# A fused attention and mixture-of-experts block: expert choice spread over steps, one row of query taps moved to ScalarE

**Trace summary.** The page is one execution under the profiler, slowest core; times in us unless marked ns, Lnnn a source line. Parts: engine busy times, 40 slices in busy tenths (PEclk is TensorE's granted clock), DMA queues, the critical chain, the costliest instruction groups (busy, mean ns, idle before and its releaser), DMA issues.

```text
span 390.4 us, 7845 instructions
## 1 busy us (share of the span) xinstructions
PE 308.2 (79%) x2169; PEld 226.1 (58%) x2169; DVE 256.2 (66%) x946; ACT 213.3 (55%) x672; POOL 174.4 (45%) x331
## 2 busy tenths in 40 slices
PE   2749889799999999897988879952119999999900
PEld 1528646565656666465655556531009999999900
DVE  0999755677778888966989767775512444444337
ACT  1048664588878888755876658730014555555500
POOL 4025500534345555523586464776630555544520
PEclk9969896999999999988999889975558999999965
DMA  7897864365543212112221220111124989894137
GB/s 210 202 321 255 277 243 122 112 193 170 168 130 88 62 50 64 32 40 64 63 56 41 67 74 9 34 30 35 36 77 108 314 261 315 272 317 141 42 122 221
DMA packets 61542, 53.09 MB, mean 136 GB/s; under 512 B 8159, under 2 KB 50063, under 8 KB 61327
## 3 DMA queue, kind: packets, MB, share of 16 engines
q1 hardware_dynamic: 56814, 46.70, 39.7%
q0 software_dynamic: 2304, 4.74, 3.6%
q10 hardware_dynamic: 2384, 1.18, 1.1%
HBM read 34.63 MB, written 16.81 MB: 132 GB/s over the span
## 4 chain that ended last, share of the span: by engine, by line
PE 51%; DVE 16%; ACT 9%; POOL 7%; DMA 7%; issue 6%; SPq 2%; DVEq 0%; ACTq 0%; POOLq 0%
PE bank L1425 9%; PE bank L1417 9%; PE bank L1237 8%; PE bank L1304 5%; POOL xs_d L481 4%; DVE room L956 4%; ACT p L722 3%; PE bank L1256 3%; PE bank L1236 2%; PE bank L1243 2%; PE bank L1327 2%; ACT room L704 2%; PE bank L1345 2%; PE bank L1286 2%; DMA histb<-in_histb 2%
## 5 line engine op out<-in xcount | busy, mean ns | idle before, releaser
L722 ACT ACTIVATE p<-bank,room 128x128 f32<-128x128 f32 x256 | 73.1, 371 | 16.0 <-DVE room L959 14.6
L1237 PE MATMUL bank<-eh_all,pre 128*128 128x512 f32 x128 | 67.8, 613 | 0.0
L837 ACT ACTIVATE room<-bank,b 128x154 f32<-128x154 f32 x128 | 39.3, 390 | 43.5 <-PE bank L1417 43.5
L693 POOL DMA_INDIRECT ys_d<-eh_all,dest x40 | 38.3, 957 | 49.4 <-DVE eh_all L1142 48.8
L956 DVE TENSOR_REDUCE room<-bank 128x4 f32<-128x512 f32 x64 | 44.1, 689 | 16.6 <-PE bank L1237 16.1
L716 ACT ACTIVATE pT<-bank 128x512 f32<-128x512 f32 x64 | 38.3, 599 | 29.4 <-PE bank L1243 28.2
L1243 PEld LDWEIGHTS bank<-ident,p 128*128 128x128 f32 x256 | 32.3, 142 | 34.5 <-issue 31.8
L1417 PE MATMUL bank<-room,w1r 128*128 128x154 f32 (+1 forms) x256 | 40.0, 300 | 0.0
L1425 PE MATMUL bank<-room,w2r 128*128 128x154 f32 x256 | 39.0, 295 | 0.1
L1243 PE MATMUL bank<-ident,p 128*128 128x128 f32 x256 | 38.6, 273 | 0.0
L1417 PEld LDWEIGHTS bank<-room,w1r 128*128 128x128 f32 x256 | 35.9, 195 | 0.1
(11 more groups left out here) (211 smaller groups left out, 627.7 us busy)
## 6 DMA issues: line engine op xcount, KB each, us to landing
w1r<-in_w SPq DMA_DIRECT2D x32, 256.0 KB, 4.3
w2r<-in_w SPq DMA_DIRECT2D x32, 256.0 KB, 3.8
kd<-pre SPq DMA_DIRECT2D x12, 256.0 KB, 3.5
eh_all<-kd SPq DMA_DIRECT2D x64, 48.0 KB
pre<-qd SPq DMA_DIRECT2D x64, 48.0 KB
xs_d<-in_c_bg SPq DMA_DIRECT2D x1, 2580.0 KB, 11.2
x<-xs_d SPq DMA_DIRECT2D x40, 64.5 KB, 2.6
ys_d<-zeros SPq DMA_DIRECT2D x8, 256.0 KB, 3.1
```

What stands on the lines that cost most here:

```text
L693: pool.indirect_dma_start(ys_d, bass.IndirectOffsetOnAxis(ap=dest[:, g:g + 1], axis=0), yrow[g % RING], None).then_inc(st_ys[g % RING], 16)
L722: ins = act.activation(p[hg % 2][:, hh, :], bank[2 + hg % 2][:, hh * T:(hh + 1) * T], ACT.Exp, bias=nm[u][:, h:h + 1])
L837: ins = act.activation(he[u % 2][:, c, :], bank[2 * (u % 2) + c // 2][:, (c % 2) * CAP:(c % 2 + 1) * CAP], ACT.Gelu, bias=b1[:, e, c:c + 1])
L1237: pe.matmul(bank[2 + hg % 2][:], qs[u][:, hg, :], kbd[u][:, :, hg, :], start=False, stop=True).then_inc(s["c_conv"], 1)
```

**Old kernel.**

- median of 3 runs: 392.06 us (391.56 to 395.09)
- the profiled execution: its time, and span of its instructions: 392.22 us, 390.4 us
- mean granted TensorE clock: 0.892
- causal stage with its tail: about 96 to 289 us
- expert stage: about 290 to 390 us
- busy share of the span: PE, VectorE (DVE), ScalarE (ACT), GpSimd (POOL): 79%, 66%, 55%, 45%
- GpSimd indirect DMA issue to xs_d (L481): 1026 ns each
- ScalarE exponential of 128x128 (L722), and its four of a step in the chain: 371 ns, 0.95 us
- copies oT4 (ACT L741) in the chain, start: 152.60, 164.73, 178.75, 215.63, 229.68, 241.87 us
- first four transposes of the expert stage in the chain, start: 290.14, 291.10, 292.02, 292.94 us

**Task.**

```python
def attention(x, ctx, ...):                  # x is layer-normalised
    q, k, v = heads(x @ Wq), heads(x @ Wk), heads(x @ Wv)
    attn = einsum('bhqd,bhkd->bhqk', q, k) * scale
    eh = gelu(ln(ctx @ hist_W + hist_b)); aw = softmax(gelu(eh @ ctx_W1 + b1) @ ctx_W2 + b2, axis=1)
    cc = sum(eh * aw, axis=1)
    kernels = softmax((gelu(ln(cc @ kg_W1 + kg_b1)) @ kg_W2 + kg_b2).reshape(B, H, 9))
    attn = conv3x3_per_head(where(mask, 0, attn), kernels)   # one 3x3 kernel for each batch and head
    p = softmax(where(mask, -inf, attn))
    return (p @ v) @ proj_W + proj_b

def experts(x, ...):                         # E = 32 experts, K = 2, F = 512, capacity 154
    probs = softmax(xt @ gate_w + gate_b)
    top_w, top_i = top_k(probs, 2)           # place of a token in its expert: running count over all tokens
    he = gelu(xe @ w1 + b1); ye = he @ w2 + b2
    return sum over the 2 choices of ye * top_w / sum(top_w), dropped where the place is past capacity

x = x + tanh(g_xattn) * attention(layernorm(x))
x = x + tanh(g_ffn) * experts(layernorm(x))
```

**Modification.**

`choose` is cut into six parts and `place` into three, which two tables put one by one into steps (for the groups of the last batches several parts stay together). The second choice's masking moves to the end of the first. The first row of weighted queries is made by ScalarE three batches ahead, in step 3, for batches 3 to 15; VectorE keeps the other two rows. The scatters of batches 0 to 7 and of 9 come one batch later; the running counts of batches 8 to 11 move from GpSimd to VectorE. The first four tiles of the expert stage are transposed into four PSUM banks instead of one.

```diff
-CHOICE = [(8, 9), (12, 13), (14, 15), (16, 16), (18, 18), (20, 20)]
-PLACE = [(10, 2), (14, 2), (16, 2), (17, 2), (18, 3), (20, 3)]
-SCATTER = {10: (0,), 11: (1,), 12: (2,), 13: (3,), 14: (4, 5), 15: (6, 7), 16: (8, 9), 17: (10, 11), 19: (12, 13), 21: (14, 15)}
+CHOOSE_AT = {(8, 1): (0, (0,)), (8, 2): (0, (1,)), (8, 3): (0, (2,)), (9, 0): (0, (3,)), (9, 1): (0, (4,)), (9, 2): (0, (5,)),
+             (12, 1): (1, (0,)), (12, 2): (1, (1,)), (12, 3): (1, (2,)), (13, 0): (1, (3,)), (13, 1): (1, (4,)), (13, 2): (1, (5,)),
+             (14, 3): (2, (0,)), (15, 0): (2, (1,)), (15, 1): (2, (2,)), (15, 2): (2, (3,)), (15, 3): (2, (4,)), (16, 0): (2, (5,)),
+             (16, 3): (3, (0, 1, 2)), (17, 0): (3, (3, 4, 5)), (18, 1): (4, (0, 1, 2)), (18, 2): (4, (3, 4, 5)),
+             (20, 1): (5, (0, 1, 2, 3, 4, 5))}
+PLACE_AT = {(10, 2): (0, (0,)), (10, 3): (0, (1,)), (11, 0): (0, (2,)), (14, 2): (1, (0,)), (14, 3): (1, (1,)), (15, 0): (1, (2,)),
+            (16, 2): (2, (0, 1, 2)), (17, 2): (3, (0, 1, 2)), (18, 3): (4, (0, 1, 2)), (20, 3): (5, (0, 1, 2))}
+COUNTS = {10: 0, 14: 1}
+SCATTER = {11: (0,), 12: (1,), 13: (2,), 14: (3,), 15: (4, 5), 16: (6, 7), 17: (8,), 18: (9, 10, 11), 19: (12, 13), 21: (14, 15)}
 LINKS = [0, 10, 20, 28, 36, 44, 52]
-LONG = 12
+LONG = 8
 EPS = 1e-5
 BIG = 1.0e30
+FIRST_BANKS = [4, 5, 6, 7]
 V_BANKS = [4, 7, 6, 4]
...
-                sp.wait_ge(s["c_qt"], 3 * b + 3)
+                sp.wait_ge(s["c_qt"], 3 * b + 3 if b < 3 else 2 * b + 5)
...
-        def choose(dve, g, k):
+        def choose(dve, g, part):
 
             n, w = GROUPS[g]
             these = slice(n, n + w)
             lgs = lg[:, n % 8:n % 8 + w, :]
             wide = [128, w, E]
             levels = down[:].rearrange("p (o e) -> p o e", o=1).broadcast_to(wide)
-            links = [LINKS[g] + k * (5 if w == 4 else 4)]
+            k = part // 3
+            links = [LINKS[g] + ((0, 2, 4, 6, 8, 10) if w == 4 else (0, 1, 3, 5, 6, 8))[part]]
+
+            def after():
+                wait(dve, s["c_route"], links[0])
 
             def link(ins):
                 ins.then_inc(s["c_route"], 1)
                 links[0] = links[0] + 1
-                dve.wait_ge(s["c_route"], links[0])
-
-            if k:
-                link(dve.scalar_tensor_tensor(lgs, oh[:, 0, these, :], -BIG, lgs, ALU.mult, ALU.add))
+
+            if part == 0:
+                dve.wait_ge(s["c_lgsb"], n + w)
+            if part in (0, 3):
+                after()
+                link(dve.tensor_reduce(top[:, k, these], lgs, AX.X, ALU.max))
+                if w == 4:
+                    after()
+                    link(dve.tensor_tensor(rank[:], lgs, top[:, k, these].rearrange("p (b o) -> p b o", o=1).broadcast_to(wide), ALU.is_ge))
+            elif part in (1, 4):
+                after()
+                if w == 4:
+                    link(dve.tensor_tensor(rank[:], rank[:], levels, ALU.mult))
+                else:
+                    for u in range(w):
+                        ins = dve.scalar_tensor_tensor(rank[:, u, :], lg[:, n % 8 + u, :], top[:, k, n + u:n + u + 1], down[:], ALU.is_ge, ALU.mult)
+                    link(ins)
+                after()
+                link(dve.tensor_reduce(left[:, k, these], rank[:, 0:w, :], AX.X, ALU.max))
             else:
-                dve.wait_ge(s["c_lgsb"], n + w)
-            link(dve.tensor_reduce(top[:, k, these], lgs, AX.X, ALU.max))
-            if w == 4:
-                link(dve.tensor_tensor(rank[:], lgs, top[:, k, these].rearrange("p (b o) -> p b o", o=1).broadcast_to(wide), ALU.is_ge))
-                link(dve.tensor_tensor(rank[:], rank[:], levels, ALU.mult))
-            else:
-                for u in range(w):
-                    ins = dve.scalar_tensor_tensor(rank[:, u, :], lg[:, n % 8 + u, :], top[:, k, n + u:n + u + 1], down[:], ALU.is_ge, ALU.mult)
-                link(ins)
-            link(dve.tensor_reduce(left[:, k, these], rank[:, 0:w, :], AX.X, ALU.max))
-            chosen = dve.tensor_tensor(oh[:, k, these, :], levels, left[:, k, these].rearrange("p (b o) -> p b o", o=1).broadcast_to(wide),
-                                       ALU.is_equal)
-            if k == 0:
-                link(chosen)
-                return
-            chosen.then_inc(s["c_chosen"], 1)
-            dve.wait_ge(s["c_chosen"], g + 1)
-            dve.tensor_tensor(cnt[:, these, :], oh[:, 0, these, :], oh[:, 1, these, :], ALU.add).then_inc(s["c_cnt"], 1)
-            if n >= LONG:
+                after()
+                chosen = dve.tensor_tensor(oh[:, k, these, :], levels, left[:, k, these].rearrange("p (b o) -> p b o", o=1).broadcast_to(wide),
+                                           ALU.is_equal)
+                if k == 0:
+                    link(chosen)
+                    after()
+                    link(dve.scalar_tensor_tensor(lgs, oh[:, 0, these, :], -BIG, lgs, ALU.mult, ALU.add))
+                    return
+                chosen.then_inc(s["c_chosen"], 1)
+                dve.wait_ge(s["c_chosen"], g + 1)
+                dve.tensor_tensor(cnt[:, these, :], oh[:, 0, these, :], oh[:, 1, these, :], ALU.add).then_inc(s["c_cnt"], 1)
+            if n >= LONG and part == 5:
                 dve.wait_ge(s["c_cnt"], g + 1)
                 for m in range(n, min(n + w, B - 1)):
                     dve.wait_ge(s["c_csum"], m + 1)
                     dve.tensor_tensor(csum[:, m + 1, :], csum[:, m, :], cnt[:, m, :], ALU.add).then_inc(s["c_csum"], 1)
 
-        def place(dve, g):
+        def place(dve, g, part):
 
             n, w = GROUPS[g]
             these = slice(n, n + w)
-            links = [g * 5]
+            links = [g * 5 + 2 * part]
+
+            def after():
+                wait(dve, s["c_pos"], links[0])
 
             def link(ins):
                 ins.then_inc(s["c_pos"], 1)
                 links[0] = links[0] + 1
-                dve.wait_ge(s["c_pos"], links[0])
-
-            dve.wait_ge(s["c_posps"], g + 1)
-            before_them = bank[0][:, 0:w * E].rearrange("p (o b e) -> p o b e", o=1, e=E).broadcast_to([128, 2, w, E])
-            link(dve.tensor_tensor(r1[:, :, 0:w, :], oh[:, :, these, :], before_them, ALU.mult))
-            link(dve.tensor_reduce(pos[:, :, these], r1[:, :, 0:w, :], AX.X, ALU.add))
-            link(dve.tensor_tensor(q1[:, :, these], pos[:, :, these], code[:, :, these], ALU.subtract))
-            link(dve.scalar_tensor_tensor(q1[:, :, these], left[:, :, these], -float(STRIDE), q1[:, :, these], ALU.mult, ALU.add))
-            link(dve.scalar_tensor_tensor(q1[:, :, these], pos[:, :, these], float(CAP), q1[:, :, these], ALU.is_lt, ALU.mult))
-            dve.scalar_tensor_tensor(qi[:, :, these], code[:, :, these], float(E * STRIDE), q1[:, :, these], ALU.add,
-                                     ALU.add).then_inc(s["c_place"], 1)
+
+            if part == 0:
+                dve.wait_ge(s["c_posps"], g + 1)
+                before_them = bank[0][:, 0:w * E].rearrange("p (o b e) -> p o b e", o=1, e=E).broadcast_to([128, 2, w, E])
+                after()
+                link(dve.tensor_tensor(r1[:, :, 0:w, :], oh[:, :, these, :], before_them, ALU.mult))
+                after()
+                link(dve.tensor_reduce(pos[:, :, these], r1[:, :, 0:w, :], AX.X, ALU.add))
+            elif part == 1:
+                after()
+                link(dve.tensor_tensor(q1[:, :, these], pos[:, :, these], code[:, :, these], ALU.subtract))
+                after()
+                link(dve.scalar_tensor_tensor(q1[:, :, these], left[:, :, these], -float(STRIDE), q1[:, :, these], ALU.mult, ALU.add))
+            else:
+                after()
+                link(dve.scalar_tensor_tensor(q1[:, :, these], pos[:, :, these], float(CAP), q1[:, :, these], ALU.is_lt, ALU.mult))
+                after()
+                dve.scalar_tensor_tensor(qi[:, :, these], code[:, :, these], float(E * STRIDE), q1[:, :, these], ALU.add,
+                                         ALU.add).then_inc(s["c_place"], 1)
 
...
-                for g, (n, w) in enumerate(GROUPS):
-                    if n < LONG and PLACE[g][0] == b:
-                        for m in range(n, n + w):
-                            add_counts(pool, m)
+                if b in COUNTS:
+                    n, w = GROUPS[COUNTS[b]]
+                    for m in range(n, n + w):
+                        add_counts(pool, m)
...
+            def first_row(b):
+                act.wait_ge(s["st_qd"], 16 * (b - 1))
+                for k in range(SHIFT3):
+                    ins = act.activation(qtap[b % 2][:, k, :], qflat[:, b * ROW:b * ROW + T], ACT.Copy, scale=taps9[:, k, b:b + 1])
+                ins.then_inc(s["c_first"], 1)
...
+                if hg == 3 and there(b + 3, B):
+                    first_row(b + 3)
...
             def query_taps(b, r):
+                if r == 0 and b > 2:
+                    return
                 if r == 0:
```

(58 more changed lines are left out.)

**Effect.** Run time went down by 3.4%.

The changed kernel takes 378.87 us (median of 4 runs, 378.14 to 381.64) against 391.81 us before: ratio 0.9664, 95% interval 0.9594 to 0.9735. It is 12.9 us faster, about twice the six that were forecast, and outside the range. Such ratios leave out the executions that took over 1.5% more than the fastest of their kernel. The profiled execution has a span of 376.6 us against 390.4 us.

What follows compares the result with a forecast made beforehand. The prediction took TensorE to bound the early batches, VectorE's choice and placing the seven late ones, and GpSimd's scatters the end. Loop -7, tail +2 and expert start -1.3 gave about -6 us: 386.0 us, range 380.0 to 392.0.

Steps and rivals of the forecast that it cites:

- What bounds the kernel: Causal stage: TensorE nearly full early, about 10.3 us a batch; later VectorE's maxima behind choice and placing, 12.75 us.
- excess of 17 us: Seven batches between the output copies of batches 7 and 14: 12.75 us each, about 17 us in excess.
- The gain of the loop: Causal stage: spreading the choice and taking the first row off VectorE together save 7 us of the 17.
- The row on ScalarE: Causal stage: 1.1 us a batch off VectorE, mostly gained in seven late batches; about 1 us a batch added on ScalarE.
- The rival, ScalarE's added microsecond on the path: Before the next step's copy: delays 13 batches, scatters cost 5 us; about 398 us; slower by over 1%: 0.10.
- The tail: GpSimd's scatters from batch step 15 on: 24 instead of 20, 5 us more, some 3 us filling waits, 2 us lost.
- The expert stage's first tiles: Expert start: four transposes no longer wait for one bank, saving about 1.3 us.

**Why the time fell twice as far as predicted.**

**The main cause.** VectorE's choice of experts was one run of dependent operations, 1.8 to 2.2 us long, between the score maxima of steps 1 and 2. Maxima, exponentials and ScalarE's output copy of step 2 came late behind it, and TensorE, which waits for that copy before it multiplies with the values, stood still for 1.9 to 2.3 us in each of batches 8, 9, 12 and 13. Each stop was followed by some 3.5 us at a granted clock of 0.50, which is the 1.2 GHz level; the windows of the four batches behind the stops show means of 0.86 to 0.88. With the choice in six parts these waits are 0.9 us at most and the clock stays at 1.00; the seven batches concerned went from 89.27 to 75.21 us. Put whole again in the changed kernel, the four choice runs alone took back 8.5 us of the 12.9 (387.39 us), and 10.0 of the 14.1 us of the seven batches. With the placing and a third group's choice whole too the kernel took 389.37 us, 10.5 us more than the changed one. In the traces the last two microseconds are not made by these further runs: the seven batches took 84.02 us against 85.24, and 3.3 us more lie ahead of batch 7 (154.97 against 151.64 us), where no edit bears.

The Trainium skill, Perfetto Trace Analysis, section Optimizing Scalar/DVE Operations, says that where these engines "aren't saturated, but are causing bubbles on other engines, breaking up instructions may allow work to be completed sooner". The trace agrees: VectorE was busy for 71.73 of 89.27 us, and cutting its run of operations took TensorE's waits for the copy from 8.5 to 2.5 us.

**What bounds the kernel: right in the main.** The prediction named TensorE for the early batches (10.3 us each, unchanged by the change) and an excess of 17 us over seven late batches, made by VectorE's runs of choice and placing. The placing did not belong there: whole again by itself it left the time at 378.79 us.

**The gain of the loop: wrong, and the step that failed.** The prediction gave spreading and the moved row together 7 of those 17 us and put every other effect in the loop at nothing; the seven batches became 14.1 us shorter. It gave no reason why ten microseconds should stay, and no price for the clock. With spreading and row both taken back, the seven batches took 84.94 us. So the two measures are worth 9.7 us there in place of 7, and 4.3 us came without them, where the prediction had counted none.

The clock was a large part of the 14.1 us. Two kernels with the same choice runs up to batch 9 and ScalarE's row show its price: with a slow stretch batch 9 took 13.89 us at 0.88, without one 12.26 us at 1.00. So a slow stretch costs 1.6 us; there were four, 6.5 of the 14.1 us. The other 7.6 us are the waits themselves and what else was late behind them. What is left over the floor of 10.34 us a batch is 75.21 - 7 x 10.34 = 2.8 us.

**The row on ScalarE: its share was put too high.** The prediction let 1.1 us a batch that VectorE loses count for "most of itself" in late batches. It took three times the mean of 375 ns; but the median is 280 ns, one operation of 1674 ns made most of the difference to the mean, and three of them overlap and take 0.67 us. With the row back on VectorE and the choice still in parts, VectorE was busy for 3.2 us more over the seven batches, which took 76.20 us against 75.21: 0.14 us a batch. The kernel took 379.0 us against 378.87. The times leave open whether the row is worth 0 or 2 us in all (ratios 0.9721 and 0.9664, whose intervals overlap).

**The rival, ScalarE's added microsecond on the path: refuted.** In the early batches, where ScalarE has the row and no choice runs, the output copies follow each other at 10.34 us before (142.26, 152.60) and 10.34 us after (142.03, 152.37). The rival's own sum was also loose: 13 batches at a full microsecond, with 5 us for the scatters, less 7 and 1.3, give about 402 us and not 398.

**The tail: direction right, size too large.** The four more scatters behind batch step 15 were to cost 2 us net of waits that they fill; the stretch grew by 0.45 us. GpSimd had waited 1.28, 1.73, 1.24 and 1.08 us for placing before, 5.3 us in all, where the prediction had counted 3. Now its last scatters follow one another nearly without a gap (at 1.26 us).

**The expert stage's first tiles: right.** 1.3 us were predicted; the three transposes that had each waited some 0.47 us for VectorE's copy now take 1.37 us together, and the first expert matmul comes 1.20 us sooner behind the last scatter.

**What was not foreseen.** The rest of the expert stage was 1.24 us longer in the trace; 1.0 us of it is one reload of the experts' rows (5.79 us before, 6.80 us after), on which no edit bears. The other kernels' traces have 4.61 to 6.29 us for it.

**What stays open.** With both measures taken back the kernel still took 386.91 us, about 0.7% under the one before. In the traces it is 5.6 us shorter: 4.3 us in the seven batches, 0.7 us ahead of them, and 1.0 us where the expert stage's first transposes no longer share a bank, with 0.4 us more elsewhere. Of the 4.3 us two missing slow stretches are 3.2. Whether a remaining edit spared them or they were missing by chance was not tried; the kernel with the four choice runs whole has the same remaining edits, and its clock fell in both places.

Nor is it settled that putting back the row made the kernel with all runs whole faster by 2.5 us (386.91 against 389.37 us), as the intervals of the two ratios overlap (0.9889 to 0.9964 and 0.9943 to 1.0017). In the seven batches the row back on VectorE costs 0.9 us (84.94 against 84.02). The kernel with ScalarE's row came 3 us later to batch 7 in its trace (154.97 against 151.91 us). There its clock stood at 0.50 from 72 to 78 us, before the first batch, where the other kernel's stood at 1.00; why it fell, no run shows.

**What to carry to other kernels.**

When one engine feeds a nearly full TensorE step by step, count the longest run of side work between two of its feeding operations, not its busy share: here 8.5 us of 12.9 came from spreading the same operations, and taking about 0.5 us a batch off the engine gave 0.14 us a batch. Take the price of an operation from its median and from how a group of them lies in the timeline, since a few slow cases can raise the mean by a third (375 against 280 ns). Look in windows of two microseconds at TensorE's granted clock behind every wait: where it fell behind a stop of about 2 us, that cost 1.6 us more. And try such runs in pairs, since two that are cheap alone (1.9 and 0.8 us) can be dear together (8.5 us), while another of the same length, in another step of the pipeline, was free.

**What the runs showed of the hardware that was not expected.**

The granted clock answered waits of TensorE of almost the same length in both ways. In all traces together, a fall followed 12 of 15 waits of 1.89 to 2.44 us for the output copy, and none of five of 1.34 to 1.71 us. In single rows: after 1.34 to 1.71 us it stayed at 1.00, after 1.89 us it fell, after 2.02 us it stayed in one kernel (batch 10, with choice and placing whole and the row on VectorE) and fell in another (batch 10, with both choices whole), after 2.31 us it fell in one kernel (batch 9, with only the first choices whole) and stayed in another (batch 9, with all choices and placings of batches 0 to 9 whole, 12.26 us at 1.00). The batch named is the one behind the wait. Thus the cost of one wait is not fixed, and kernels with such runs can differ by one or two stretches of 1.6 us without a difference in work.

The executions of one kernel differ too. With choice and placing whole and the row on VectorE, eight executions took 386.1 to 388.8 us at a mean granted clock of 0.900 to 0.905, and two took 390.1 and 390.6 us at 0.892. The Trainium skill, TensorE: Matmul & The Clock Gate, section What's actually happening, says that one kernel can begin with 6, 11 or 14 matmuls at the slow level from run to run. The spread of the mean clock over executions of one kernel agrees with a slow level that varies from run to run; it does not show where in the kernel it lies, as each kernel has one trace.
